# A decoder layer on one core: first-layer rows from a transposed input, the second layer's head product moved into the attention steps, and reordered cross-attention rounds

## The chip, the cores and the metric

The kernel runs on one core of a Trainium2 chip. The metric is the device time of one execution in microseconds; before the change it was taken in three runs.

## The reference

The input is x with 2 x 1024 rows of 256 numbers. Cut to what matters:

```python
h = x + global_latent_attn(rmsnorm(x, n1))   # layer 0: causal, keys and values through a latent of 64
a = h + local_gqa_attn(rmsnorm(h, n2))       # layer 1: causal, window of 64; 16 heads, 4 key heads, head size 16
x = layernorm(x + a)
x = layernorm(x + cross_attn(x, ctx))        # 77 context rows per batch, 16 heads
x = layernorm(x + moe(x))                    # router over 8 experts, top 2, SwiGLU of width 1024
```

Both attention layers rotate queries and keys (rope) and normalise each head; each batch of 1024 rows attends to itself.

## The kernel before

The 2048 rows are 16 tiles of 128 rows. The work has four stages, one behind the other on every engine: loads and first projections; 19 attention steps; 21 cross-attention rounds; routing and 23 expert blocks of 256 rows, with the output.

**Attention steps.** Lists that are worked out when the program is built set the order. `MOMENTS` is a sequence of moments; step `s` has at least eight of them, and the numbers `k` from 0 to 7 name its eighths. In step s the scores and values of layer 0, tile s, and of layer 1, tile s-3 (`LOCAL`), are computed in halves, one at each moment. The rest of a tile is bound to moments by name. Layer 0, tile s+3, goes through ten stages (`FRONT[0]` to `FRONT[9]`): PE turns the rows (`rows0_turn`, a pair of transposes into `ps_x`, bank 6 of PSUM), DVE copies them (`rows_out`), PE projects them to queries, keys and values (`project`, into bank 7), ACT copies the result (`raw_out`), DVE, POOL and ACT rotate and normalise, DVE splits queries and keys into two 16-bit parts (`split`), and SP issues two DMA transposes (`turn_stacks`) whose result the scores read. The first three tiles pass through these stages ahead of step 0 (`PRELUDE`). For tile s-1 of layer 0 the step also holds the turn of its heads (`heads0_turn`, k=2), their product with the output weights (`heads0_product`, k=4, bank 7), the add to the rows (`residual`, k=5), the turn of the new rows (`rows1_turn`, k=6) and, in the next step, the projection for layer 1. Every engine runs its instructions in this order; a wait holds everything behind it on its engine. The heads of layer 1 are normalised into `OA` and stay there until the rounds. In step 18 PE computes keys and values of the context (`context`, lines 1308 and 1312) and DVE evacuates them (lines 948 to 961).

SP issues every load first, in the order of lines 404 to 430, and the DMA transposes behind them.

**Cross-attention rounds.** Round i holds one stage each of several tiles: of tile i the turn of layer 1's heads (`heads_turn`), the product with the output weights (`heads_product`, line 1466), the add (`attended`), the statistics and the normalised rows (`rows`, line 1038); of tile i-1 turn and query product (line 1481); of tile i-2 scores (1493), masking (1046), maximum, difference and exponential; of tile i-3 the turn of the probabilities in two halves (1505), each copied by ACT (682), values (1515), and the turn of the result (1523); of tile i-4 turn and output product, called the mixed product (1538), its add (1073), statistics, and a root worked out by ACT and POOL; of tile i-5 the turn and the router product (1553). The scores write banks 0 to 3, and the mixed product bank 3:

```python
ps_cq, ps_cwo = PS[:, 1, 0:D], PS[:, 3, 0:D]
...
if t >= MIX - 1:
    pe.wait_ge(s_oxe, t - MIX + 2)
    pe.wait_ge(s_x2, t - MIX + 2)
```

So the scores of a round wait for DVE's add of the mixed product before them (`s_x2`).

## Time and profile before

| | |
|---|---|
| runs | 1037.06, 1039.85, 1042.66 us, median 1039.85 |
| profiled execution | 1041.13 us, span 1039.3 us |
| busy share of the span | PE 84%, DVE 63%, ACT 56%, POOL 35% |
| mean granted clock of PE | 0.939 of 2.4 GHz |
| chain that ended last | PE 70%, ACT 10%, DVE 9%, issue 5%, DMA 4% |

PE stands for TensorE (PEld its weight loads), DVE for VectorE, ACT for ScalarE, POOL for GpSimd and SP for the engine that issues transfers; L12 is line 12 of the kernel. Shares over the whole span mix stages with different limits, so the stages have to be read one by one. A float32 matmul appears in the trace as two records, so x4 is two instructions of the program. `[0.61 <-DVE X L1073]` says that the engine was idle for 0.61 us before the instruction, until DVE's instruction of line 1073 had ended.

### The profile page before, as it was taken

The page shows a single profiled execution, that of the slowest core. Times are in us where ns is not written, and L with a number is a line of the kernel's source. Part 1 is how long each engine was busy: PE and PEld are TensorE (multiplying, and loading weights), DVE is VectorE, ACT ScalarE, POOL GpSimd, SP SyncE. Part 2 cuts the span into 40 slices and gives each one's busy share as a digit, 9 for nine tenths or more (in the row PEclk, how much of TensorE's full clock was granted, in tenths as well). Part 3 has the DMA queues.
Part 4 walks back from the last instruction along what each step waited for, and adds up shares of the span by engine and source line. Part 5 has one row for each costly group of instructions (what it writes and reads, how often), then busy time and mean ns, then how long its engine had stood idle before and what let it go on. Part 6 is the DMA issues. An engine that isn't in the chain of part 4 may idle for free.

```text
span 1039.3 us, 20125 instructions
## 1 busy us (share of the span) xinstructions
PE 876.7 (84%) x7356; PEld 657.7 (63%) x7356; DVE 659.8 (63%) x1203; ACT 585.4 (56%) x853; POOL 366.5 (35%) x629
## 2 busy tenths in 40 slices
PE   4679999799998688888873189999999999999990
PEld 2233333333333366666652189999999999999990
DVE  3666665776535467776744966676767576767633
ACT  1356787466785235555540255656566665757533
POOL 3454343554223124333300232434344434343321
PEclk9999999999999769999995589999999999999995
DMA  9321221131201000000003457575766666676515
GB/s 271 62 46 37 41 45 34 37 57 37 42 17 31 16 1 2 21 2 21 1 22 106 164 213 228 173 232 189 227 197 220 204 200 219 189 234 179 155 22 172
DMA packets 87735, 113.41 MB, mean 109 GB/s; under 512 B 57963, under 2 KB 77112, under 8 KB 78840
## 3 DMA queue, kind: packets, MB, share of 16 engines
q1 hardware_dynamic: 78840, 100.52, 31.3%
q0 software_dynamic: 8832, 12.06, 6.4%
q8 instruction: 38, 0.62, 0.2%
q14 instruction: 25, 0.20, 0.1%
HBM read 87.53 MB, written 12.45 MB: 96 GB/s over the span
## 4 chain that ended last, share of the span: by engine, by line
PE 70%; ACT 10%; DVE 9%; issue 5%; DMA 4%; POOL 1%; SPq 1%; ACTq 0%; DVEq 0%; POOLq 0%
PE PS L1601 12%; PE PS L1603 12%; PE PS L1602 12%; PE PS L1419 6%; PE PS L1351 5%; ACT PF L660 3%; PE PS L1396 3%; PE PS L1505 3%; PE PS L1466 2%; PE PS L1390 2%; ACT CPT L682 2%; PE PS L1538 2%; PE PS L1515 2%; PE PS L1371 2%; PE PS L1426 1%
## 5 line engine op out<-in xcount | busy, mean ns | idle before, releaser
L1601 PE MATMUL PS<-XH,WH 128*128 128x256 f32 x736 | 212.1, 288 | 1.7 <-DVE XL L1244 1.4
L660 ACT ACTIVATE PF<-PS 128x1024 f32<-128x1024 f32 x190 | 185.1, 1024 | 44.6 <-PE PS L1396 44.5
L1603 PE MATMUL PS<-XH,WL 128*128 128x256 f32 x736 | 210.0, 285 | 0.0
L1602 PE MATMUL PS<-XL,WH 128*128 128x256 f32 x736 | 209.9, 285 | 0.0
L1240 DVE TENSOR_TENSOR WL<-RAWW,WH 128x2048 fp32r<-128x2048 f32 x69 | 157.8, 2288 | 28.3 <-ACT WH L765 28.3
L1601 PEld LDWEIGHTS PS<-XH,WH 128*128 128x128 f32 x736 | 142.9, 194 | 2.3 <-DVE XL L1244 1.8
L1602 PEld LDWEIGHTS PS<-XL,WH 128*128 128x128 f32 x736 | 143.1, 194 | 0.0
L1603 PEld LDWEIGHTS PS<-XH,WL 128*128 128x128 f32 x736 | 142.9, 194 | 0.0
L765 ACT CAST WH<-RAWW 128x2048 fp32r<-128x2048 f32 x69 | 131.3, 1903 | 16.6 <-DMA RAWW<-in_experts 16.6
L612 POOL DMA_INDIRECT YA<-EO,NOW x46 | 91.6, 1992 | 129.0 <-DMA YA<-EO,NOW 69.6
L776 ACT ACTIVATE SG<-PS 128x512 f32<-128x512 f32 x92 | 55.1, 598 | 117.2 <-PE PS L1603 116.2
L1252 DVE TENSOR_TENSOR HF<-SG,PS 128x512 f32<-128x512 f32 x92 | 62.9, 684 | 85.3 <-ACT SG L776 85.3
L1419 PE MATMUL PS<-PF,VF 128*32 128x512 f32 (+1 forms) x816 | 103.5, 581 | 4.4 <-ACT PF L660 4.4
L1601 PE MATMUL PS<-WH,HH 128*128 128x256 f32 x368 | 104.1, 283 | 0.0
L1602 PE MATMUL PS<-WL,HH 128*128 128x256 f32 x368 | 104.1, 283 | 0.0
L1603 PE MATMUL PS<-WH,HL 128*128 128x256 f32 x368 | 104.1, 283 | 0.0
L1396 PE MATMUL PS<-QT,KT 64*128 64x256 f16 (+1 forms) x816 | 72.2, 270 | 9.1 <-ACT PF L660 8.8
L784 ACT CAST HH<-HF 128x512 fp32r<-128x512 f32 x92 | 57.1, 621 | 37.4 <-DVE HF L1252 37.4
L1259 DVE TENSOR_TENSOR HL<-HF,HH 128x512 fp32r<-128x512 f32 x92 | 63.5, 691 | 17.8 <-ACT HH L784 17.8
L1601 PEld LDWEIGHTS PS<-WH,HH 128*128 128x128 f32 x368 | 70.7, 192 | 0.0
L1602 PEld LDWEIGHTS PS<-WL,HH 128*128 128x128 f32 x368 | 70.7, 192 | 0.0
L1603 PEld LDWEIGHTS PS<-WH,HL 128*128 128x128 f32 x368 | 70.7, 192 | 0.0
(205 smaller groups left out, 1508.6 us busy)
## 6 DMA issues: line engine op xcount, KB each, us to landing
RAWW<-in_experts SPq DMA_DIRECT2D x69, 1024.0 KB, 5.0
XD<-X SPq DMA_DIRECT2D x4, 512.0 KB, 3.0
YA<-X SPq DMA_DIRECT2D x4, 512.0 KB, 5.3
X<-YA SPq DMA_DIRECT2D x8, 256.0 KB, 4.9
out<-X SPq DMA_DIRECT2D x8, 256.0 KB, 2.1
X<-in_x SPq DMA_DIRECT2D x1, 1024.0 KB, 8.3
hide<-in_hides SPq DMA_DIRECT2D x1, 800.0 KB, 5.2
X<-in_x SPq DMA_DIRECT2D x1, 768.0 KB, 7.1
```

The lines of the kernel that those rows point to most:

```text
L612: pool.indirect_dma_start(YA[:, :], bass.IndirectOffsetOnAxis(NOW[:, 1, par, a:a + 1], 0), EO[:, par, a, :], None, compute_op=ALU.add).the ...
L660: act.activation(PF[:, n % GSLOTS], ps_s[:, n % GBANKS].rearrange("p e n -> p (e n)"), ACT.Exp, scale=SCALE).then_inc(s_gexp, 1)
L765: act.copy(WH[par][:, w, :], RAWW[:, w, :]).then_inc(s_wh, 1)
L784: act.copy(HH[par][:, 2 * q:2 * q + 2, :], HF[:, q % 2]).then_inc(s_hh, 1)
L1240: dve.tensor_tensor(WL[par][:, w, :], RAWW[:, w, :], WH[par][:, w, :].bitcast(F32), ALU.subtract).then_inc(s_wlo, 1)
L1252: dve.tensor_tensor(HF[:, q % 2], SG[:, q % 2], PS[:, 2 * (q % 2):2 * (q % 2) + 2, BLK:2 * BLK], ALU.mult).then_inc(s_hm, 1)
L1259: dve.tensor_tensor(HL[par][:, 2 * q:2 * q + 2, :], HF[:, q % 2], HH[par][:, 2 * q:2 * q + 2, :].bitcast(F32), ALU.subtract).then_inc(s_hl, 1)
L1396: last = pe.matmul(ps_s[:, n % GBANKS, e, at:at + 2 * w], KT[l][rows, g, keys:keys + P], QT[l][rows, g * 2:g * 2 + 2, queries:queries + w] ...
L1419: last = pe.matmul(into, VF[l][:, k % RING if l else k, g, :], p, start=first, stop=final, skip_group_check=True)
L1601: pe.matmul(into, hs, hm, start=start, stop=False, skip_group_check=True)
L1602: pe.matmul(into, hs, lm, start=False, stop=False, skip_group_check=True)
L1603: return pe.matmul(into, ls, hm, start=False, stop=stop, skip_group_check=True)
```

## The change

- The host also passes the input transposed (`xT`). `XT0` holds all of it, and the projections of layer 0 read it directly: `rows0_turn` and its copy are gone, `FRONT` begins two moments earlier, and SP has three more loads (2 MB). The first group of loads, on which the first projection waits, holds the key and value weights, the norm, the query weights and the first part of `xT`; rope and hide follow behind the first rows.
- The turn and product of layer 1's heads move from round i into the step behind that of the tile (`heads1_turn` at k=4, `heads1_product` at k=6, `heads_in` and `attended` on DVE at k=5 and 7), through `ps_x` and `ps_w`, the banks 6 and 7 that the steps use already; only tile 15 stays in the rounds. `OA` shrinks to a ring of four tiles. The next second-layer projection waits for `s_x1`, the add of `attended`.
- `split` becomes two parts: `rotated` (rotation, head norm, values) runs an eighth earlier than before, and `split` is what remains.
- `context` moves from step 18 to step 17; two of its memsets and the scaling of the mask go to step 1.
- In the rounds the mixed product goes to bank 7 and the scores' wait for `s_x2` goes; the router product moves one round later (`LOGITS`, 22 rounds in all); on PE the turn of tile i-4 comes ahead of the values and the query product behind them; ACT and DVE follow, and the roots of the first norm are worked out one tile ahead.

The diff, cut:

```diff
-EIGHTHS, STAGES, APART = 8, 10, 3
-PRELUDE = APART * (AHEAD - 1) + STAGES // 2 + 1
+EIGHTHS, FIRST, STAGES, APART = 8, 2, 10, 3
+PRELUDE = APART * (AHEAD - 1) + STAGES // 2 + 1 - FIRST
...
-    return APART * t + stage if t < AHEAD else EIGHTH[t - AHEAD + stage // EIGHTHS, stage % EIGHTHS]
+    return max(0, APART * t + stage - FIRST) if t < AHEAD else EIGHTH[t - AHEAD + stage // EIGHTHS, stage % EIGHTHS]
...
+QUERY, SCORE, PROBS, MIX, ROUTE, LOGITS = 1, 2, 3, 4, 5, 6
...
-        OA = mb("OA", [P, NT, D])
+        OA = mb("OA", [P, RING, D])
+        AT = mb("AT", [P, 2, DC, P])
...
-        XT = eb("XT", [P, 2, 2, DC, P])
+        XT0 = eb("XT0", [P, DC, T])
+        XT1 = eb("XT1", [P, 2, DC, P])
...
-        ps_xm, ps_oxt, ps_at, ps_rt = (PS[:, a, b:b + D].rearrange("p (c n) -> p c n", c=DC)
-                                       for a, b in ((0, 0), (2, 0), (7, 0), (7, D)))
-        ps_cq, ps_cwo = PS[:, 1, 0:D], PS[:, 3, 0:D]
-        ps_wo = PS[:, 7, 0:D]
+        ps_xm, ps_oxt, ps_rt = (PS[:, a, b:b + D].rearrange("p (c n) -> p c n", c=DC)
+                                for a, b in ((0, 0), (2, 0), (7, D)))
+        ps_cq, ps_cwo = PS[:, 1, 0:D], PS[:, 7, 0:D]
...
-            sp.dma_start(X[:, 0:2, :], xv[:, 0:2, :]).then_inc(s_load[0], 16)
-            sp.dma_start(identF[:], ident).then_inc(s_load[0], 16)
             sp.dma_start(kvd_sb[:], kvdT).then_inc(s_load[1], 16)
             sp.dma_start(kvup_sb[:], kvup).then_inc(s_load[1], 16)
             sp.dma_start(nw[:, 0, :], n1).then_inc(s_load[1], 16)
             sp.dma_start(W[0][:, :, 0:D], wq0.rearrange("(c p) n -> p c n", p=P)).then_inc(s_load[1], 16)
-            sp.dma_start(rope_sb[:], rope).then_inc(s_load[1], 16)
-            sp.dma_start(hide[:], hides).then_inc(s_load[1], 16)
+            sp.dma_start(XT0[:, :, 0:2 * P], xTv[:, :, 0:2 * P]).then_inc(s_load[1], 16)
+            sp.dma_start(X[:, 0:2, :], xv[:, 0:2, :]).then_inc(s_load[0], 16)
+            sp.dma_start(identF[:], ident).then_inc(s_load[0], 16)
+            sp.dma_start(rope_sb[:], rope).then_inc(s_load[5], 16)
+            sp.dma_start(hide[:], hides).then_inc(s_load[5], 16)
+            sp.dma_start(XT0[:, :, 2 * P:8 * P], xTv[:, :, 2 * P:8 * P]).then_inc(s_load[2], 16)
...
+            sp.dma_start(XT0[:, :, 8 * P:T], xTv[:, :, 8 * P:T]).then_inc(s_load[3], 16)
...
-            for i in range(NT + ROUTE):
+            roots(0, 0)
+            for i in range(NT + LOGITS):
+                if i + 1 < NT:
+                    roots(0, i + 1)
                 if i < NT:
-                    roots(0, i)
                     output_bias(i)
                 if 0 <= i - MIX < NT:
                     roots(1, i - MIX)
...
-            for i in range(NT + ROUTE):
+            guesses(0, 0)
+            for i in range(NT + LOGITS):
                 at = lambda late: 0 <= i - late < NT
                 if at(PROBS):
                     probs_out(i - PROBS, 0)
-                if at(0):
-                    guesses(0, i)
+                if i + 1 < NT:
+                    guesses(0, i + 1)
                 if at(QUERY):
                     rows_out(i - QUERY)
                 if at(PROBS):
                     probs_out(i - PROBS, 1)
                 if at(ROUTE):
                     routed_out(i - ROUTE)
+                if at(MIX):
+                    mixed_out(i - MIX)
+                if at(PROBS):
+                    heads_out(i - PROBS)
                 if at(QUERY):
                     queries(i - QUERY)
-                if at(PROBS):
-                    heads_out(i - PROBS)
-                if at(MIX):
-                    mixed_out(i - MIX)
                 if at(SCORE):
...
-            def rows_out(l, t):
-
-                dve.wait_ge(s_xt[l], t + 1)
+            def rows_out(t):
+
+                dve.wait_ge(s_xt, t + 1)
                 if t >= 2:
-                    dve.wait_ge(s_proj[l], t - 1)
-                dve.tensor_copy(XT[:, l, t % 2], ps_x).then_inc(s_xte[l], 1)
+                    dve.wait_ge(s_proj[1], t - 1)
+                dve.tensor_copy(XT1[:, t % 2], ps_x).then_inc(s_xte, 1)
...
-            def split(l, t):
+            def rotated(l, t):
...
+            def split(l, t):
+                a = t % 2
...
-                into = OA[:, t, :] if l else OA0[:, t % 2, :]
+                if l and t >= RING:
+                    dve.wait_ge(s_at, t - RING + 1)
+                into = OA[:, t % RING, :] if l else OA0[:, t % 2, :]
...
+            def heads_in(t):
+
+                dve.wait_ge(s_at, t + 1)
+                if t >= 2:
+                    dve.wait_ge(s_wo, t - 1)
+                dve.tensor_copy(AT[:, t % 2], ps_x).then_inc(s_ate, 1)
+
+            def statistics_of(n, t):
+
+                dve.bn_stats(ST[:, t, :], X[:, t, :]).then_inc(s_stat2[n], 1)
+                dve.wait_ge(s_stat2[n], t + 1)
+                dve.bn_aggr(MV[:, t, :], ST[:, t, :]).then_inc(s_var[n], 1)
+
+            def attended(t):
+
+                dve.wait_ge(s_wo, t + 1)
+                dve.wait_ge(s_x0a, t + 1)
+                dve.tensor_tensor(X[:, t, :], X[:, t, :], ps_w, ALU.add).then_inc(s_x1, 1)
+                dve.wait_ge(s_x1, t + 1)
+                statistics_of(0, t)
+
+            def context_constants():
+
+                dve.wait_ge(s_cload, NCLOAD)
+                dve.memset(VX[:, :, HD + 1:VC32], 0.0)
+                dve.memset(VX[:, :, HD:HD + 1], 1.0)
+                dve.tensor_scalar(MF[:], MF[:], FMAX, None, ALU.mult)
...
+                if k == 5 and is_tile(s - AFTER - 1):
+                    rotated(1, s - AFTER - 1)
                 if k == 6 and is_tile(s - AFTER - 1):
                     split(1, s - AFTER - 1)
                 if k == 7 and is_tile(s - AFTER):
-                    rows_out(1, s - AFTER)
-                if k == 3 and s == NT + AFTER + 1:
+                    rows_out(s - AFTER)
+                if m in FRONT[7]:
+                    rotated(0, FRONT[7][m])
+                if k == 5 and 0 <= s - LOCAL - 1 < NT - 1:
+                    heads_in(s - LOCAL - 1)
+                if k == 7 and 0 <= s - LOCAL - 1 < NT - 1:
+                    attended(s - LOCAL - 1)
+                if k == 1 and s == 1:
+                    context_constants()
+                if k == 3 and s == NT + AFTER:
                     context()
...
-            for i in range(NT + ROUTE):
+            for i in range(NT + LOGITS):
                 at = lambda late: 0 <= i - late < NT
-                if at(0):
-                    heads_in(i)
                 if at(SCORE):
                     masked(i - SCORE)
+                if at(LOGITS):
+                    logits(i - LOGITS)
                 if at(ROUTE):
                     kept(i - ROUTE)
-                if at(0):
-                    attended(i)
                 if at(SCORE):
                     maximum(i - SCORE)
                     below_maximum(i - SCORE)
                 if at(0):
                     rows(i)
-                if at(ROUTE):
-                    logits(i - ROUTE)
+                if i == 0:
+                    heads_in(NT - 1)
+                if i == 1:
+                    attended(NT - 1)
...
+                pe.wait_ge(s_x1, NT - LOCAL)
...
-            def rows0_turn(t):
-
-                if t in (0, 2, 8):
-                    group = {0: 0, 2: 2, 8: 3}[t]
-                    pe.wait_ge(s_load[group], 16 * (2 if group == 0 else 1))
-                if t:
-                    pe.wait_ge(s_xte[0], t)
-                if t - AHEAD - AFTER > 0:
-                    pe.wait_ge(s_xte[1], t - AHEAD - AFTER)
-                turned(X[:, t, :], ps_x, s_xt[0])
...
+                    if t >= LOCAL:
+                        pe.wait_ge(s_x1, t - LOCAL + 1)
                 for c in range(DC):
-                    last = pe.matmul(ps_p, XT[:, l, t % 2, c, :], W[l][:, c, :], start=(c == 0), stop=(c == DC - 1))
+                    rows = XT1[:, t % 2, c, :] if l else XT0[:, c, t * P:(t + 1) * P]
...
+            def heads1_turn(t):
+
+                pe.wait_ge(s_gnorm, TILE_NO[1, t] + 1)
+                pe.wait_ge(s_hate, min(t + LOCAL + 1, NT))
+                pe.wait_ge(s_xte, min(t + LOCAL, NT))
+                if t:
+                    pe.wait_ge(s_ate, t)
+                if t == NT - LOCAL:
+                    pe.wait_ge(s_ckb, 1)
+                turned(OA[:, t % RING, :], ps_x, s_at)
+
+            def heads1_product(t):
+
+                pe.wait_ge(s_ate, t + 1)
+                pe.wait_ge(s_res, min(t + LOCAL + 1, NT))
+                pe.wait_ge(s_raw[1], min(t + LOCAL, NT))
+                if t:
+                    pe.wait_ge(s_x1, t)
+                for c in range(DC):
+                    last = pe.matmul(ps_w, AT[:, t % 2, c, :], WO[1][:, c, :], start=(c == 0), stop=(c == DC - 1))
+                last.then_inc(s_wo, 1)
...
-                if m in FRONT[0]:
-                    rows0_turn(FRONT[0][m])
...
-                if k == 2 and s == NT + AFTER + 1:
+                if k == 2 and s == NT + AFTER:
                     context()
-
-            def heads_turn(t):
-
-                if t == 0:
-                    pe.wait_ge(s_gnorm, len(TILES))
-                if t > ROUTE:
-                    pe.wait_ge(s_rle, t - ROUTE)
-                elif t:
-                    pe.wait_ge(s_x1, t)
-                turned(OA[:, t, :], ps_at, s_at)
-
-            def heads_product(t):
-
-                pe.wait_ge(s_ate, t + 1)
-                for c in range(DC):
-                    last = pe.matmul(ps_wo, AT[:, t % 2, c, :], WO[1][:, c, :], start=(c == 0), stop=(c == DC - 1))
-                last.then_inc(s_wo, 1)
+                if k == 4 and 0 <= s - LOCAL - 1 < NT - 1:
+                    heads1_turn(s - LOCAL - 1)
+                if k == 6 and 0 <= s - LOCAL - 1 < NT - 1:
+                    heads1_product(s - LOCAL - 1)
...
-                    pe.wait_ge(s_x2, t - MIX + 2)
...
+                if t == 0:
+                    pe.wait_ge(s_ate, NT)
+                else:
                     pe.wait_ge(s_ox, t)
                 for h in range(H):
                     j = h % G
             def mixed_product(t):
 
                 pe.wait_ge(s_oxe, t + 1)
-                if t:
+                if t == 0:
+                    pe.wait_ge(s_x1, NT)
+                else:
                     pe.wait_ge(s_x2, t)
+                    pe.wait_ge(s_rte, t)
+                if t >= LOGITS - MIX:
+                    pe.wait_ge(s_rle, t - (LOGITS - MIX) + 1)
...
+                pe.wait_ge(s_x2, min(t + LOGITS - MIX, NT))
...
+            pe.wait_ge(s_gnorm, len(TILES))
+            for i in range(NT + LOGITS):
                 at = lambda late: 0 <= i - late < NT
-                if at(0):
-                    heads_turn(i)
+                if i == 0:
+                    heads1_turn(NT - 1)
                 if at(SCORE):
                     cross_scores(i - SCORE)
-                if at(0):
-                    heads_product(i)
                 if at(PROBS):
                     probs_turn(i - PROBS, 0)
+                if at(LOGITS):
+                    router_product(i - LOGITS)
                 if at(QUERY):
                     rows_turn(i - QUERY)
+                if i == 1:
+                    heads1_product(NT - 1)
                 if at(PROBS):
                     probs_turn(i - PROBS, 1)
                 if at(ROUTE):
                     router_turn(i - ROUTE)
+                if at(MIX):
+                    mixed_turn(i - MIX)
+                if at(PROBS):
+                    cross_values(i - PROBS)
                 if at(QUERY):
                     query_product(i - QUERY)
...
-        "x": a["x"].reshape(T, D),
+        "x": a["x"].reshape(T, D), "xT": a["x"].reshape(T, D).T,
```

Three places show what moves in the instruction streams. PE, one whole steady round behind the mixed product, before (OA are heads of layer 1, XS normalised rows, CPX and CPT probabilities before and after their turn, X rows for the router, OX and CT results of the cross attention):

```order
L1318 MATMUL PS<-identF,OA 128x128 x2
L1493 MATMUL PS<-KZ,QG 128x154 x8
L1466 MATMUL PS<-WO,AT 128x256 x2
L1505 MATMUL PS<-identF,CPX 77x128 x8
L1318 MATMUL PS<-identF,XS 128x128 x2
L1505 MATMUL PS<-identF,CPX 77x128 x8
L1318 MATMUL PS<-identF,X 128x128 x2
L1481 MATMUL PS<-XM,WX 128x128 x4
L1553 MATMUL PS<-RW,RT 128x8 x2
L1515 MATMUL PS<-CPT,VX 32x128 x16
L1318 MATMUL PS<-identF,OX 128x128 x2
L1523 MATMUL PS<-identF,CT 128x128 x4
```

And now, up to the next mixed product:

```order
L1529 MATMUL PS<-KZ,QG 128x154 x8
L1541 MATMUL PS<-identF,CPX 77x128 x8
L1596 MATMUL PS<-RW,RT 128x8 x2
L1349 MATMUL PS<-identF,XS 128x128 x2
L1541 MATMUL PS<-identF,CPX 77x128 x8
L1349 MATMUL PS<-identF,X 128x128 x2
L1349 MATMUL PS<-identF,OX 128x128 x2
L1553 MATMUL PS<-CPT,VX 32x128 x16
L1518 MATMUL PS<-XM,WX 128x128 x4
L1561 MATMUL PS<-identF,CT 128x128 x4
L1581 MATMUL PS<-WX,OXT 128x256 x2
```

The turn of OA and the product with WO are gone, the router product stands ahead of the turn of XS, and the turn of OX and the values stand ahead of the query product.

DVE, the last tile's rotation and split (R, RN, VF, QS, KS) and the context (KB, VX, KZ) near the end of the steps, before:

```order
L884 TENSOR_TENSOR R<-R 128x320
L889 TENSOR_TENSOR RN<-R,rn 128x320
L893 TENSOR_SCALAR VF<-RAW,rn 128x4x16
L901 CAST QS<-RN 128x16x32
L902 CAST KS<-RN 128x16x16
L904 TENSOR_TENSOR QS<-RN,QS 128x16x16
L905 TENSOR_TENSOR KS<-RN,KS 128x16x16
L929 COPY OT<-PS 128x512
L935 RECIPROCAL OD<-PS 128x16
L940 TENSOR_TENSOR OA<-PS,OD 128x4x4x16
L948 TENSOR_SCALAR KB<-PS,xb 128x154 x2
```

And now:

```order
L993 TENSOR_SCALAR KB<-PS,xb 128x154 x2
L995 TENSOR_TENSOR VX<-PS,BV 77x16x16 x2
L1001 TENSOR_TENSOR KZ<-KB,small_sb 128x154 x4
L895 TENSOR_TENSOR R<-R 128x320
L900 TENSOR_TENSOR RN<-R,rn 128x320
L904 TENSOR_SCALAR VF<-RAW,rn 128x4x16
L965 COPY AT<-PS 128x256
L916 CAST QS<-RN 128x16x32
L917 CAST KS<-RN 128x16x16
L919 TENSOR_TENSOR QS<-RN,QS 128x16x16
L920 TENSOR_TENSOR KS<-RN,KS 128x16x16
```

The context has come ahead of the last tile's rotation and split, and the copy of a tile of heads (AT) stands between the two.

## Rows read from the trace of the kernel before

**Rows 1.** Windows; columns: stretch, us, busy us of PE, PEld, DVE, ACT, POOL, PEclk, DMA, GB/s
```profile
0.00:29.60 29.60, 11.44 (x22) 5.64 (x22) 13.01 (x36) 5.07 (x13) 12.16 (x34) 1.00 0.87 252
29.60:354.10 324.50, 288.73 (x2358) 110.13 (x2359) 199.11 (x526) 215.37 (x306) 127.11 (x282) 0.97 0.21 39
354.10:561.70 207.60, 159.08 (x1536) 126.83 (x1536) 129.30 (x240) 96.31 (x208) 59.96 (x176) 0.90 0.03 11
```

**Rows 2.** Waits of PE from 60 to 340 us: total us, times, longest
```profile
PE PS L1396 <- ACT PF L660: 8.8, 15, 1.6
```

**Rows 3.** Timeline inside attention steps 9 and 10: start us, us, engine, line, op
```profile
216.87 1.13 PE L1371 MATMUL PS<-WO,AT 128*128 128x256 f32 x4
...
223.27 0.41 DVE L854 COPY XT<-PS 128x256 f32<-128x256 f32 x1
...
223.75 1.56 PE L1351 MATMUL PS<-W,XT 128*128 128x384 f32 x4
```

**Rows 4.** Timeline of the start (SPq is SP issuing transfers)
```profile
12.74 2.92 PE L1351 MATMUL PS<-W,XT 128*128 128x384 f32 x4 [1.05 <-DVE XT L854]
...
22.47 0.44 SPq L430 DMA_DIRECT2D RW<-in_router  x1
...
25.11 1.30 SPq L438 DMA_TRANSPOSE KT<-KS  x1
...
29.62 0.64 PE L1390 MATMUL PS<-hide 64*64 64x512 f16 x4 [6.08 <-DMA QT<-QS]
```

**Rows 5.** Timeline of the last two attention steps
```profile
341.05 0.89 DVE L905 TENSOR_TENSOR KS<-RN,KS 128x256 f16<-128x256 f32 x1
...
344.52 1.22 PE L1308 MATMUL PS<-ctx_sb,WX 128*128 128x154 f32 x8
...
347.39 0.41 PE L1390 MATMUL PS<-hide 64*64 64x512 f16 x4
...
349.45 1.01 DVE L958 TENSOR_TENSOR KZ<-KB,small_sb 128x154 f32<-128x154 f32 x4
...
354.12 0.41 PE L1318 MATMUL PS<-identF,OA 128*128 128x128 f32 x2 [0.90 <-DVE OA L940]
```

**Rows 6.** Timeline of cross rounds 15 and 16
```profile
504.39 1.03 PE L1538 MATMUL PS<-WX,OXT 128*128 128x256 f32 x4
...
515.32 1.03 PE L1538 MATMUL PS<-WX,OXT 128*128 128x256 f32 x4
...
516.96 0.81 PE L1493 MATMUL PS<-KZ,QG 32*128 32x154 f32 x16 [0.61 <-DVE X L1073]
...
517.69 1.10 PE L1505 MATMUL PS<-identF,CPX 128*77 128x128 f32 x8
517.82 1.44 DVE L1046 TENSOR_TENSOR CLG<-PS,MF 128x1232 f32<-128x1232 f32 x1 [0.33 <-PE PS L1493]
...
519.41 0.41 PE L1318 MATMUL PS<-identF,XS 128*128 128x128 f32 x2 [0.62 <-DVE CLG L1046]
...
521.02 1.01 ACT L682 COPY CPT<-PS 77x1024 f32<-77x1024 f32 x1 [0.80 <-PE PS L1505]
...
522.90 1.08 PE L1515 MATMUL PS<-CPT,VX 77*32 77x128 f32 x32
...
525.18 1.03 PE L1538 MATMUL PS<-WX,OXT 128*128 128x256 f32 x4
```

**Rows 7.** Timeline of the first cross rounds
```profile
359.87 2.08 PE L1466 MATMUL PS<-WO,AT 128*128 128x256 f32 x4 [2.43 <-DVE AT L1017]
...
363.96 2.08 PE L1481 MATMUL PS<-XM,WX 128*128 128x128 f32 x8 [1.59 <-ACT XM L687]
...
377.26 1.92 PE L1505 MATMUL PS<-identF,CPX 128*77 128x128 f32 x8
```

**Rows 8.** Windows late in the cross rounds, columns as in rows 1
```profile
510.00:530.00 20.00, 15.78 (x180) 12.65 (x181) 13.41 (x22) 11.61 (x24) 4.74 (x15) 1.00 0.08 27
530.00:540.00 10.00, 6.88 (x64) 5.49 (x62) 4.12 (x8) 4.66 (x8) 0.81 (x5) 0.83 0.01 2
```

69 lines of the change are left out of this document (26 added, 43 removed).

## The prediction

> **What bounds the kernel now.** I read the views in this order: the windows, to split the span; PE's waits inside the longest stretch; then timelines of one place of each kind. In the windows [rows 1] the reader sees that the attention steps take 324.5 us with PE busy for 288.7 of them, and the cross-attention rounds 207.6 us with PE busy for only 159.1. The waits say the same of the steps: the longest kind of wait, PE for an exponential of ACT, costs 8.8 us in 280 [rows 2]. So whatever PE gets to do inside a step is paid nearly in full, and a step is a poor place to hide work. The rounds are different. Round 15, which still turns and multiplies the second layer's heads, takes 10.93 us from one mixed product to the next (504.39 to 515.32); round 16, without heads, takes 9.86 (to 525.18) [rows 6]. That second figure is still far from PE's own work: PE waits 0.61 us for DVE's add of the mixed product, which reads the bank the scores write into, and 0.62 for DVE's masked logits. The rounds are a chain over three engines, and order and banks set its length. The expert blocks behind them are not touched.
>
> **Start.** The first projection starts at 12.74, having waited for DVE's copy [rows 4]. Now it needs no turn and no copy, and its loads stand ahead of the large rope and hide tables, so I expect it some 3 to 4 us earlier. That gains nothing by itself, because the first scores wait for the DMA transposes of tile 0, which SP issues after all of its loads. The last load is issued at 22.47, the first transpose at 25.11, and the scores start at 29.62 [rows 4]. One issue takes 0.44 us, so 27 of them would take 12 us; that SP is busy until 22.9 says that full queues hold it back. The change adds 2.1 MB (the transposed input) to these loads. The stretch moved 252 GB/s in the mean [rows 1], at which they take 8.3 us; the lower bound is 0, if the queues swallow them. I take 5.5 to 6, since part of the mean is the idle time before the first bytes. SP is then free at about 28.7, and the first transpose goes out 3.6 us late, with those of tile 1 right behind it, which were late before. Some is caught up, so I charge **+3**. Steps 0 to 3 lose four turns of layer 0 on PE, at 0.4 us each (a pair of transposes: 0.41) [rows 5]: **-1.5**.
>
> **Attention steps 4 to 15.** Each gets one second-layer turn (0.4) and one output product. The same product of layer 0 occupies PE for 1.13 us [rows 3], about 1.0 from its start to that of the next instruction: +1.4. Steps 4 to 12 lose the layer-0 turn, -0.4. DVE exchanges one copy for another and gets the add and the statistics. The next second-layer projection now waits for this add, since both use bank 7. Before, it started at 223.75, 0.48 after the start of the copy it waits for, at 223.27 [rows 3]; now the rotation of tile s+3 and the add stand between copy and projection on DVE, about 1.6 us, while PE arrives 1.4 later because of its own new work. So a new stall of 0.2 takes the place of that of the layer-0 projection on its copy, about as long. Nine steps at +1.0 and three at +1.4 are 13.2. Part of it fills the waits for exponentials; I take a third of 8.8 off: **+10**. Bounds: +5 if all those waits are filled, +30 if the add is late by another 1.5 us in each step.
>
> **Steps 16 to 18.** The context products move from step 18 to step 17. Before, they stood ahead of the last tile's scores (344.52 to 347.39) [rows 5], while that tile's DMA transposes ran, begun when its split ended at 341.94: they cost about 1 us. Now PE does them about 8 us earlier, and DVE evacuates them (to 350.46 before, 2.4 us without the constants that left) ahead of the last tile's rotation and split. DVE first waits for PE's 2.9 us of products. I put the split's end at 345.6 instead of 341.9. From a first transpose to the scores it takes 4.5 us, as at the start (25.11 to 29.62) [rows 4], so scores start at 350.1 instead of 347.39, +2.7. The heads product and the statistics of tile 14 then stand in the last tile's values and turn, +1.3: **+4**. What is late next is the last turn of the loop (354.12) [rows 5]. The steps as a whole: +3 - 1.5 + 10 + 4 = **+15.5**.
>
> **First rounds.** From the loop's first turn (354.12) to the first query product (363.96) lie 9.84 us [rows 5, 7]: turn, copy, product, add, statistics and root of tile 0. Nearly all of that is now done in the steps; the query product needs the normalised rows, a turn, a copy, and waits for one heads product of 2.08 (tile 15's), 3.2 us in all: -6.6. From there to the first turn of probabilities (377.26) lie 13.3 us with two more products of 2.08 in between [rows 7]; without them, and with their adds partly beside other work, -2.9. **-9.5**.
>
> **Thirteen rounds**, from 377.26 to 517.69, 140.4 us [rows 6, 7]. I start from round 16, the old order without heads, 9.86. (a) The mixed product moves to bank 7, so the scores no longer wait for DVE's add; the masking then starts behind the statistics on DVE rather than behind the scores, and DVE was idle for 0.33 there: -0.33, passed on through the wait of the next turn. (b) The second copy of probabilities ends at 522.03 but its reader starts at 522.90, because query and router product stand between. Now only two turns do: -0.87. (c) From there to the mixed product lay 2.28 us, with a wait for ACT's copy; the query product (2.08 at half clock, so 1.05) now fills that wait, and with the turn of heads behind it I get 2.56: +0.3. That is 9.0 a round, 117 us: **-23.4**. DVE then works 6.5 us of the 9 and ACT as much; exponentials end just before PE needs them, which is the next thing to be late. Bounds 8.5 and 9.9.
>
> **Tail.** Rounds 16 and 17 gain 0.9 each; the router product of tile 14 leaves the path to the last mixed product, 0.8; the 22nd round holds only what stood at the end of the 21st: **-2.5**.
>
> **Sum.** -9.5 - 23.4 - 2.5 + 15.5 = -19.9. The profiled execution took 1041.1 us (its span 1039.3), so 1021.2; it stands 1.3 over the median of the three runs, 1039.9. I forecast **1020 us**.
>
> **Clock.** Late in the rounds the granted clock is 1.00 from 510 to 530, when round 16 already has no heads product, and 0.83 from 530 to 540, when queries and scores have ended too [rows 8]. So the loss of the heads products alone did not bring the clock down there. The Trainium skill speaks against this change: its page "TensorE: Matmul & The Clock Gate", in Part 4 on PE-mode transpose, says that transposes do not count as busy work for the clock. By that rule the rounds, left with a larger share of turns, could fall to 1.2 GHz, and the sum would be that of the fourth rival; the trace agrees only for the rounds behind 530.
>
> **Rivals.**
> 1. The steps absorb the gain. The add behind the rotation on DVE makes each projection wait 1.2 us more than I charge: 12 x 1.3 = +16, 1036 us. For it: DVE and PE meet there within 0.5 us already [rows 3]. Against: DVE is busy for 199 of 324 us [rows 1].
> 2. SP is not held back (deep queues), or later steps catch up fully: the start gives back 3 us and more, and early waits for copies are gone: about 1012.
> 3. The rounds stay at 9.9 us, because a stage that I see beside PE (statistics, guess, root and the exponential on ACT) closes the chain: 13 x 0.9 = +12, 1032 us.
> 4. Slower than before: the clock in the rounds. PE works about 7.8 us in round 16 (15.78 of 20) [rows 8]; the lower level costs a factor of 1.84 (2.08 against 1.13 for the same product) [rows 3, 7], so such a round takes 14 us instead of 9, +5. From four such rounds on the change loses; with all sixteen it is 1020 + 80 = 1100. Against it stands round 16.
> 5. The change does not do what it says: the transposed input saves nothing and only the start is worse (bound +8). That lies inside the range of the forecast, as the rounds carry the gain.
>
> **Chances.** The forecast (with 1009 to 1030 of its own) 0.64; rival 1 0.13; rival 2 0.10; rival 3 0.08; rival 4 0.05. The range takes in rivals 1 to 3: 1008 to 1036. A measurement of this kernel can tell about 0.5% from no change, 5 us, so faster means below 1034.6. All of the forecast and of rivals 2 and 3 lie there, and a fifth of rival 1: faster 0.86, the same 0.08, slower 0.06.
>
> **What would show it.** First scores at 33 instead of 29.6, with SP issuing loads until 28 or later; no wait of a layer-0 projection for a copy; the loop of rounds beginning near 370; 9.0 us between mixed products, with PE's clock at 1.00; rounds ending near 542. I am wrong if a steady round is over 9.9, if the rounds begin after 380, or if the clock falls before the last queries.

## The result and the profile after

The changed kernel took 1013.69 us (median of four runs, 1011.63 to 1015.15) against 1040.19 for the kernel before on the same chip (1037.06 to 1042.66): a ratio of 0.9745, 95% interval 0.9712 to 0.9778. The profiled execution has a span of 1010.8 us, against 1039.3. First the windows of the changed kernel, cut at the first scores, at the first turn of the rounds' loop and at the end of the last logits:

```profile
0.00:35.70 35.70, 9.97 (x16) 4.46 (x17) 13.56 (x39) 5.07 (x13) 13.51 (x39) 0.84 0.95 271
35.70:370.40 334.70, 298.40 (x2423) 118.02 (x2423) 210.65 (x568) 216.49 (x312) 128.95 (x286) 0.98 0.22 37
370.40:531.50 161.10, 128.43 (x1446) 106.65 (x1446) 108.39 (x179) 96.20 (x202) 42.65 (x166) 0.94 0.04 14
531.50:1010.80 479.30, 417.43 (x3440) 415.13 (x3440) 318.59 (x403) 268.46 (x326) 170.64 (x138) 0.93 0.61 190
```

Beside [rows 1]: the start is 6.1 us longer, the steps 10.2, the rounds 46.5 shorter (207.6 to 161.1), the rest 1.7 longer (the kernels below, but the two with work added there, have 477.1 to 478.9: scatter). The whole, stage by stage:

| from, to | before | after | difference | predicted |
|---|---|---|---|---|
| start to the loop's first turn | 354.1 | 370.4 | +16.2 | +15.5 |
| to the first turn of probabilities | 23.1 | 10.3 | -12.9 | -9.5 |
| thirteen rounds | 140.4 | 114.1 | -26.4 | -23.4 |
| to the end of the last logits | 44.0 | 36.8 | -7.2 | -2.5 |

**Start.** SP's queue and PE, beside [rows 4]:

```profile
30.07 0.44 SPq L434 DMA_DIRECT2D RW<-in_router  x1
30.55 1.29 SPq L442 DMA_TRANSPOSE KT<-KS  x1
```
```profile
9.16 2.90 PE L1379 MATMUL PS<-W,XT 128*128 128x384 f32 x4 [1.76 <-DVE W L1011]
...
35.72 0.64 PE L1441 MATMUL PS<-hide 64*64 64x512 f16 x4 [15.44 <-DMA QT<-QS]
```

The first projection is 3.6 us earlier, as foreseen. Then PE waits 15.44 us for the DMA transposes, the first of which goes out behind the last load, 5.4 us later than before; the scores start 6.1 us later.

**End of the steps**, beside [rows 5] (all engines, selected rows from 347 us on):

```profile
347.81 1.29 PE L1339 MATMUL PS<-ctx_sb,WX 128*128 128x154 f32 x8 [0.52 <-issue]
...
350.94 0.66 DVE L993 TENSOR_SCALAR KB<-PS,xb 128x154 f32<-128x154 f32 x2 [1.61 <-PE PS L1343]
...
353.21 0.48 DVE L895 TENSOR_TENSOR R<-R 128x320 f32<-128x320 f32 x1
...
355.63 0.90 DVE L920 TENSOR_TENSOR KS<-RN,KS 128x256 f16<-128x256 f32 x1
...
361.06 0.41 PE L1441 MATMUL PS<-hide 64*64 64x512 f16 x4 [2.23 <-DMA QT<-QS]
```

DVE waits for the context products, evacuates them, and only then rotates and splits the last tile (split's end 356.53), whose scores wait for their transposes.

**A steady round**, PE and DVE, beside [rows 6]:

```profile
441.79 1.03 PE L1581 MATMUL PS<-WX,OXT 128*128 128x256 f32 x4
442.75 0.81 PE L1529 MATMUL PS<-KZ,QG 32*128 32x154 f32 x16
443.49 1.10 PE L1541 MATMUL PS<-identF,CPX 128*77 128x128 f32 x8
...
445.44 0.41 PE L1349 MATMUL PS<-identF,XS 128*128 128x128 f32 x2 [0.51 <-DVE CLG L1076]
445.69 1.09 PE L1541 MATMUL PS<-identF,CPX 128*77 128x128 f32 x8
...
447.88 1.08 PE L1553 MATMUL PS<-CPT,VX 77*32 77x128 f32 x32 [0.66 <-ACT CPT L690]
448.89 1.16 PE L1518 MATMUL PS<-XM,WX 128*128 128x128 f32 x8
449.88 0.60 PE L1561 MATMUL PS<-identF,CT 128*128 128x128 f32 x4
450.32 0.38 PE L1581 MATMUL PS<-WX,OXT 128*128 128x256 f32 x1
```
```profile
442.86 0.42 DVE L1103 TENSOR_TENSOR X<-X,PS 128x256 f32<-128x256 f32 x1
...
443.87 1.42 DVE L1076 TENSOR_TENSOR CLG<-PS,MF 128x1232 f32<-128x1232 f32 x1
```

A round takes 8.53 us (441.79 to 450.32), not 9.0. The second turn of probabilities (445.69) ends two strands from the mixed product that are nearly equal: add, statistics and masking on DVE with the turn of rows (which waits 0.51), and scores, first turn of probabilities and ACT's copy of it (to 445.63). Behind it come the second copy, values, query product and turn of heads.

### The profile page after: what moved, and what is told of

It is laid out like the page before. It is cut to its first block, busy times and chain, and to the rows that moved or that the text cites. A ratio compares the mean times of both kernels' runs of the same rounds, so it can differ in the third digit from the quotient of the medians.

```text
span 1010.8 us, 20154 instructions
## 1 busy us (share of the span) xinstructions
PE 854.2 (85%) x7324; PEld 644.3 (64%) x7324; DVE 651.2 (64%) x1187; ACT 586.2 (58%) x853; POOL 355.7 (35%) x629
## 4 chain that ended last, share of the span: by engine, by line
PE 69%; DVE 10%; ACT 8%; issue 4%; DMA 3%; SPq 3%; POOL 1%; DVEq 0%; ACTq 0%; POOLq 0%
PE PS L1645 13%; PE PS L1647 13%; PE PS L1646 13%; PE PS L1470 6%; PE PS L1379 4%; PE PS L1447 4%; ACT PF L668 3%; PE PS L1441 2%; ACT CPT L690 2%; PE PS L1541 2%; DVE CLG L1076 2%; PE PS L1518 2%; PE PS L1553 2%; PE PS L1398 2%; PE PS L1581 2%
## 5 line engine op out<-in xcount | busy, mean ns | idle before, releaser
L1270 DVE TENSOR_TENSOR WL<-RAWW,WH 128x2048 fp32r<-128x2048 f32 x69 | 157.8, 2288 | 28.1 <-ACT WH L774 28.1
```

The source lines that it names most:

```text
L1270: dve.tensor_tensor(WL[par][:, w, :], RAWW[:, w, :], WH[par][:, w, :].bitcast(F32), ALU.subtract).then_inc(s_wlo, 1)
```

## The experiments

Ratios are to the kernel before, run beside each; the changed kernel stands at 0.9745, and 0.001 is about 1 us. "Loop" is the start of the loop's first turn, 370.37 in the changed kernel. Of each kernel one execution was traced, so a difference between two traces can hold scatter of the clock as well as the edit.

### Late loads

```diff
                     turn_stacks(0, FRONT[9][m])
+                    if FRONT[9][m] == 2:
+                        late_rows()        # the last group of xT and x
+                        late_constants()   # the 13 loads that count in s_cload
```

> Against the changed kernel: the last two row loads and the thirteen loads of the cross-attention constants are issued behind the DMA transposes of tile 2. Theory (SP's queues hold the transposes back): the split of tile 0 is ready at about 21.6 us, so its transposes go out at 22 to 26 instead of 30.6, and the first scores start at 27 to 30 instead of 35.7. Of the 6.1 us that the changed kernel's start is late, only 2.1 were left at step 4, so I expect the total to fall by 2 to 4 us, and the loop of rounds to begin near 367. Rival A (the transposes are slow because the same DMA engines still carry data, not because of their issue): first scores stay at 33 or later, total unchanged within 1 us. Rival B (the start passes through in full): total falls by 6 or more. Rival C: the loads collide with the first steps and the gain is given back, total unchanged, with first scores early.

Ratio 0.9775 (0.9750 to 0.9799), 3 us over the changed kernel with intervals that overlap, though the first scores start at 26.2. The loop is at 374.19, 3.8 later; 2.0 of that lie in steps 2 and 9, with falls of the clock to 0.83. The 9.5 us at the first scores are lost in one wait of PE, which goes back to one of DVE:

```profile
52.26 2.04 PE L1404 MATMUL PS<-WO,AT 128*128 128x256 f32 x4 [10.72 <-DVE AT L934]
```
```profile
50.65 0.46 DVE L990 MEMSET VX<- 77x480 f32 x1 [10.48 <-DMA RW<-in_router]
```

DVE's memset needs none of the loaded data; the wait in front of it, for the mask behind it, held up everything else. Moved from step 1 to step 3:

```diff
-                if k == 1 and s == 1:
+                if k == 1 and s == 3:
                     context_constants()
```

> Against the changed kernel, and the late loads mended: in the first try the first scores came at 26.2 us, 9.5 earlier, but DVE then waited in step 1 for the constants of the cross-attention (memsets and mask scaling), and PE's output product of tile 0 waited 10.72 for DVE. Here DVE's work on these constants moves from step 1 to step 3. Theory (the start passes through to the end of the steps, since the kernel with turned rows kept 4.5 of its 6.4 us): the loop of rounds begins near 362 instead of 370.4, total down by 7 to 9 us. Rival A (early steps wait for weights or rows of tiles 8 and up, or for transposes queued behind the late loads): total down by 0 to 3. Rival B (the start is caught up in steps 0 to 3 anyway, as I read the changed kernel at first): total down by 2 to 4.

Ratio 0.9674 (0.9653 to 0.9696), loop at 361.07, 9.3 earlier. SP issues the first transpose at 21.57, and PE starts the scores:

```profile
26.15 0.64 PE L1447 MATMUL PS<-hide 64*64 64x512 f16 x4 [5.96 <-DMA QT<-QS]
```

So of 9.6 us at the first scores, 9.3 arrive at the end of the steps: a late start of this size is not caught up, against my first reading. Small differences are: seven kernels of this document have the same code up to the rounds (the changed one and those from "Mixed product in bank 3" on, without the last), and their scores start anywhere from 34.1 to 36.6, but their output products of tile 2 from 80.6 to 81.3.

### Context products back in step 18

```diff
-                if k == 2 and s == NT + AFTER:
+                if k == 2 and s == NT + AFTER + 1:
                     context()
```

(DVE's part and two semaphore counts follow.)

> Against the changed kernel: the context products and their evacuation go back from step 17 to step 18, all else stays. Theory (they delay the last tile's rotation and split on DVE): from the layer-0 output product of tile 15 to the loop's first turn it takes 28.0 to 29.0 us instead of 31.15, and the total falls by 2 to 3 us. Rival A (the same work costs the same in either place): within 1 us of the changed kernel. Rival B (in step 18 it stands between the last tile's values and what is now also there, the heads product of tile 14): total rises by 1 to 2 us.

Ratio 0.9725 (0.9699 to 0.9751). From the output product of tile 15 (340.39) to the loop (368.52) 28.1 us instead of 31.15. The traces show 3.0 us, as the theory had it; the 2 us by the timed runs have intervals that overlap, so they show it only weakly.

### Turned rows: the transposed input undone

```diff
-            sp.dma_start(XT0[:, :, 8 * P:T], xTv[:, :, 8 * P:T]).then_inc(s_load[3], 16)
...
+                dve.tensor_copy(XT0[:, :, t * P:(t + 1) * P], ps_x).then_inc(s_xte0, 1)
...
+                if m in FRONT[0]:
+                    rows0_turn(FRONT[0][m])
```

> Against the changed kernel: the transposed input is not loaded; PE turns each tile of layer 0 into bank 6 and DVE copies it, as before the change, at the same places of the steps. Theory: without 2.1 MB of loads the first scores start at 29 to 31 us instead of 35.7, of which about 2 are left at step 4; each of the 13 turns that lie behind the start costs PE 0.4 us, 5.2 in all. Total: 5 - 2 = 3 us slower than the changed kernel, loop of rounds at 373 to 374. Rival A (turns are covered by other waits, the transposed input only makes the start late): 2 us faster than the changed kernel. Rival B (the waits for DVE's copy come back too): 6 or more slower.

Ratio 0.9742 (0.9714 to 0.9770): no difference from the changed kernel. Without the 2.1 MB SP issues its last load at 23.98 instead of 30.07, and the scores start at 29.23 instead of 35.72; the loop is at 365.91 instead of 370.37. So from scores to loop the thirteen turns cost 2.0 us, where I had 0.4 for each: 1.1 up to the output product of tile 3 (four turns), 0.9 for the nine behind it. PE's waits between 60 and 340 us show where they went, in this kernel and then in the changed one:

```profile
PE PS L1463 <- ACT PF L667: 8.7, 15, 1.6
...
PE PS L1457 <- ACT PF L667: 2.9, 9, 0.7
```
```profile
PE PS L1447 <- ACT PF L668: 9.6, 15, 1.6
PE PS L1441 <- ACT PF L668: 4.5, 11, 1.3
```

The kernel with turns waits 2.5 us less for exponentials (11.6 against 14.1). Nine turns at 0.4 are 3.6, so some two thirds of their time fills such waits.

### The second layer's heads left out of the steps

```diff
-                dve.tensor_tensor(X[:, t, :], X[:, t, :], ps_w, ALU.add).then_inc(s_x1, 1)
+                dve.tensor_tensor(X[:, t, :], X[:, t, :], ps_w if t == NT - 1 else OA[:, t % RING, :], ALU.add).then_inc(s_x1, 1)
...
-                    heads_in(s - LOCAL - 1)
...
-                    heads1_turn(s - LOCAL - 1)
...
-                    heads1_product(s - LOCAL - 1)
```

> This kernel leaves out the turn, the copy and the output product of the second layer's heads for tiles 0 to 14; their rows get the heads themselves added, so the output differs, and add and statistics stay on DVE. Against the changed kernel, theory (PE pays for nearly all that it is given in a step): 12 steps at 1.0 to 1.1 and 2 to 3 us in the last steps, so the loop begins 14 to 16 us earlier, near 355, and the total falls by as much. Rival A (the other half of the rise is DVE's and the waits': the add that the next projection waits for, still there): the loop begins only 6 to 8 us earlier. Rival B (PE pays for the work in full, 1.4 us in each of 15 steps): 21 us.

Ratio 0.9683 (0.9655 to 0.9711), 6 us; loop at 367.57, only 2.8 earlier. But the traced execution took 1008.23 us, 3 more than the median of its five, and it lost 3.3 us before any of its code differs: the output product of tile 2 starts at 84.10 instead of 80.80. Counted from there the loop comes 6.1 earlier.

The distance between output products of layer 0 says more. In steps 4 to 7 each is shorter by 1.1 us (21.8 to 20.7 and 21.5 to 20.4 in the first two), in steps 12 to 15 by 1.1 to 1.2, and in steps 10 and 11 by 0.3 to 0.4; but in steps 8 and 9 they grow by 1.1 and 1.6. The windows of these (PE alone: busy time, granted clock, DMA share, GB/s), this kernel first, then the changed one:

```profile
190.00:200.00 10.00, 6.56 (x40) 0.83 0.27 53
...
210.00:220.00 10.00, 7.38 (x30) 0.66 0.43 80
```
```profile
190.00:200.00 10.00, 7.41 (x57) 1.00 0.21 40
...
210.00:220.00 10.00, 7.33 (x52) 1.00 0.41 79
```

The granted clock falls there. The kernel before, which also has no heads in its steps, shows the same (upper two lines); but so does the kernel with late loads as first tried, which has them (lower line):

```profile
190.00:200.00 10.00, 9.70 (x67) 0.86 0.38 69
200.00:210.00 10.00, 7.51 (x47) 0.83 0.21 39
```
```profile
210.00:220.00 10.00, 7.83 (x50) 0.83 0.27 53
```

That is the only fall below 1.00 between 90 and 340 us in the twelve traces with heads in the steps, against two in each of the two without. So it goes with the missing work, but one execution of each does not show that the missing work is its cause. What is shown: the moved work costs 1.1 us in each of eight steps with the clock at 1.00 in both (in steps 10 and 11 only 0.3 to 0.4, which I haven't traced). From step 3 on the loop came 6.1 us earlier, near what rival A said (6 to 8), but not by its mechanism: most steps pay nearly in full, and in two the clock takes the gain back.

### Mixed product in bank 3

```diff
-        ps_cq, ps_cwo = PS[:, 1, 0:D], PS[:, 7, 0:D]
+        ps_cq, ps_cwo = PS[:, 1, 0:D], PS[:, 3, 0:D]
...
+                    pe.wait_ge(s_x2, t - MIX + 2)
```

> Against the changed kernel: the mixed product writes bank 3 again, and the scores of the next round wait for DVE's add of it. Theory (my term a, 0.33 a round): a steady round takes 8.9 instead of 8.53, total up by 5 us (13 to 15 rounds). Rival A (the wait was hidden behind other work in the new order): 8.5 a round, total unchanged. Rival B (the full wait of 0.61 comes back, because the masking now starts behind the scores, and PE waits for it in the turn of rows): 9.1 to 9.2, total up by 9.

Ratio 0.9849 (0.9829 to 0.9870); a round takes 9.21, so the bank is worth 0.68. PE and DVE:

```profile
448.05 0.81 PE L1530 MATMUL PS<-KZ,QG 32*128 32x154 f32 x16 [0.60 <-DVE X L1103]
...
448.91 1.44 DVE L1076 TENSOR_TENSOR CLG<-PS,MF 128x1232 f32<-128x1232 f32 x1 [0.34 <-PE PS L1530]
```
```profile
440.71 1.01 ACT L690 COPY CPT<-PS 77x1024 f32<-77x1024 f32 x1 [0.78 <-PE PS L1542]
...
441.77 0.87 PEld L1542 LDWEIGHTS PS<-identF,CPX 128*77 128x77 f32 x8 [0.31 <-ACT CPT L690]
```

The scores start 1.64 behind the mixed product (446.41) instead of 0.96. The masking shifts by only 0.4, but the first turn of probabilities stands behind the scores on PE, and the second waits for ACT's copy of the first: this strand carries the full 0.68, and the second turn of the probabilities starts 4.57 behind the mixed product instead of 3.90. The number is that of rival B, but the turn of rows is not where PE pays for it: its wait for the masking is 0.27, shorter than the 0.51 of the changed kernel.

### Query product ahead of the values

```diff
+                if at(QUERY):
+                    query_product(i - QUERY)
                 if at(MIX):
                     mixed_turn(i - MIX)
                 if at(PROBS):
                     cross_values(i - PROBS)
-                if at(QUERY):
-                    query_product(i - QUERY)
```

(ACT's copy of it moves likewise.)

> Against the changed kernel: the query product goes back ahead of the turn of the mixed heads and of the values, and ACT's copy of it ahead of the others, as before the change. Theory (my terms b and c without the router product: the query product stands on the way from the second copy of probabilities to the mixed product): 8.53 + 0.87 - 0.3 = 9.1 a round, total up by 8 us. Rival A (the copy of the probabilities covers the query product, only PE's total work counts): 8.5 to 8.7, total up by 0 to 3. Rival B (it fills a wait of PE better than behind the values): faster, 8.2.

Ratio 0.9747 (0.9721 to 0.9774), 8.53 a round, not one hundredth more. ACT and PE in this kernel:

```profile
447.20 1.01 ACT L690 COPY CPT<-PS 77x1024 f32<-77x1024 f32 x1 [0.50 <-PE PS L1541]
447.22 1.06 PE L1518 MATMUL PS<-XM,WX 128*128 128x128 f32 x8
...
448.42 1.08 PE L1553 MATMUL PS<-CPT,VX 77*32 77x128 f32 x32
...
450.21 0.66 PE L1561 MATMUL PS<-identF,CT 128*128 128x128 f32 x4 [0.71 <-ACT CT L718]
```

PE waits in two places of a round: for the copy of probabilities ahead of the values, and for the copy of heads behind them. In the changed kernel the first wait is 0.66 and the second is filled; here the second is 0.71 and the first is filled. From the end of the copy of probabilities to the mixed product it is 2.49 us in both: 0.05 and 2.44 there, 0.21 and 2.28 here. Rival A came true.

### Router product in its own round, and the old rounds

```diff
-QUERY, SCORE, PROBS, MIX, ROUTE, LOGITS = 1, 2, 3, 4, 5, 6
+QUERY, SCORE, PROBS, MIX, ROUTE, LOGITS = 1, 2, 3, 4, 5, 5
...
                     query_product(i - QUERY)
+                if at(LOGITS):
+                    router_product(i - LOGITS)
```

(DVE's copy of the logits moves likewise, and the query product stands ahead of the values.) The second kernel adds the edit of bank 3.

> The kernel with the query product ahead of the values, and besides it the router product of a tile again in the round of its turn, between query product and mixed turn (as before the change, only bank 7 is kept). With the query product alone moved a round stayed at 8.53. Theory (of the 0.87 between the second copy of probabilities and its reader before the change, 0.2 was PE's and the other 0.65 the router product with its wait for ACT's copy): 8.53 + 0.65 = 9.2 a round, total up by 8 to 10 us against the changed kernel. Rival A (the router product is as neutral as the query product; then something on DVE or ACT makes the difference): 8.5 to 8.6. Rival B (the mixed product now also waits for DVE's copy of the logits, as both lie in bank 7): over 9.4.

> The same with the mixed product in bank 3: the rounds as before the change, but without the heads' product. Theory (the parts add up: 8.53 + 0.68 for the bank + 0.65 for the router product): 9.86 a round, what round 16 of the kernel before took; total 18 to 20 us over the changed kernel. Rival (the parts overlap, and what is left lies in DVE's order or in the turn of mixed heads ahead of the values, which stay as in the changed kernel): 9.2 to 9.6.

Ratios 0.9998 (0.9968 to 1.0028) and 1.0009 (0.9991 to 1.0027): both stand where the kernel before stands. In the first, PE and ACT:

```profile
460.53 1.01 ACT L690 COPY CPT<-PS 77x1024 f32<-77x1024 f32 x1 [0.50 <-PE PS L1541]
...
461.44 0.37 ACT L732 COPY RT<-PS 128x256 f32<-128x256 f32 x1
...
461.86 0.61 PE L1596 MATMUL PS<-RW,RT 128*128 128x8 f32 x4 [0.26 <-ACT RT L732]
...
462.68 1.08 PE L1553 MATMUL PS<-CPT,VX 77*32 77x128 f32 x32
```

ACT copies the turned rows for the router only behind the copy of probabilities; so router product and mixed turn come behind it too, and the values start 1.14 after its end instead of 0.21. That is 0.93, and an undisturbed round takes 9.45 (mixed products at 405.11 and 414.56), more than the 9.2 of the theory. Rival B named over 9.4, but its mechanism does not occur: DVE's copy of the logits (462.84) is done 2.4 us before the mixed product (465.37). Later rounds alternate between 9.87 and 10.6, because the clock falls in the course of every pair:

```profile
415.00:420.00 5.00, 4.14 (x43) 3.38 (x42) 4.39 (x8) 2.72 (x8) 1.96 (x10) 1.00 0.00 2
420.00:425.00 5.00, 4.04 (x50) 3.32 (x50) 2.32 (x6) 3.48 (x7) 0.72 (x1) 0.85 0.00 0
425.00:430.00 5.00, 4.32 (x35) 2.98 (x34) 3.63 (x7) 2.06 (x6) 1.26 (x7) 0.81 0.02 3
```

The old rounds take 10.13 with the clock at 1.00 until 520, which is 8.53 + 0.68 + 0.92: at the same clock the parts add up. Over round 16 of the kernel before (9.86) it is 0.27 more, and all of it lies ahead of the values, which start 7.84 behind the mixed product instead of 7.58; from there to the next mixed product it is 2.28 in both. The mixed turn, which stood behind the values and now stands ahead of them, is the likely reason; no run moves it alone.

### Do turns hold the clock?

```diff
+            pe.wait_ge(s_rle, NT)
+            for r in range(120):
+                pe.transpose(PS[:, 6, r % 4 * P:(r % 4 + 1) * P], identF[:], identF[:])
             pe.wait_ge(s_route, NSHARES)
```

The control has `pe.matmul(..., identF[:], identF[:], start=True, stop=True)` in its place.

> The changed kernel with work added that no result needs: behind the last logits PE turns the identity 120 times in a row (pairs of 128x128, as in the rounds). PE's clock is at 0.5 to 0.6 there. If turns count as work for the clock, it rises to 1.00 within the row of turns, and one takes about 0.2 us from then on (0.33 at the lower level); total up by 5 to 20 us. If they do not count (the rule in the Trainium skill, "TensorE: Matmul & The Clock Gate", Part 4: PE-mode transpose), the clock stays at 0.50 for all of them, some 37 us.

> The same with 120 products of the identity with itself (128x128, float32), the control for the row of turns. By either theory the clock rises to 1.00 within the row. If it did not, the place would be at fault and the row of turns would tell nothing.

The two kernels took 1023.90 and 1034.04 us, in one run each. PE of the kernel with turns, and its windows (PE alone); under it the control:

```profile
535.05 16.10 PE L1632 MATMUL PS<-identF 128*128 128x128 f32 x120 [0.26 <-DVE LG L1116]
```
```profile
535.00:540.00 5.00, 4.95 (x23) 0.50 1.01 340
540.00:545.00 5.00, 5.00 (x45) 0.92 0.33 113
545.00:550.00 5.00, 5.00 (x48) 1.00 0.00 0
```
```profile
535.00:540.00 5.00, 5.00 (x40) 0.85 0.77 261
540.00:545.00 5.00, 5.00 (x47) 1.00 0.00 0
```

The clock rises from 0.50 to 1.00 within the row of turns and stays there, and 5 us then hold 48 instead of 23, or 0.10 and 0.22 us for one (I had expected 0.2 and 0.33). (A turn leaves one record and a product two, so the control lasts longer.) Turns count as work for the clock here. The rule of the Trainium skill, "TensorE: Matmul & The Clock Gate", Part 4: PE-mode transpose, does not hold for these float32 turns, and the measurement decides.

### The faster version

Late loads, mended, and the context products in step 18.

> The mended late loads together with the context products back in step 18. Theory: the two gains add, 8 and 2 to 3, about 1003 us or a ratio of 0.965 to the kernel before. Rival: they overlap nowhere but the clock gives some of it back (a dip behind the steps, as in the other kernels), 1006.

1001.64 us, ratio 0.9656 (0.9638 to 0.9675), faster than both kernels; loop at 356.21. It met the theory (1003 us, 0.965). It and the mended late loads alone (0.9674) can't be told apart by the runs; the loop is 4.9 earlier in the profiled pair, 3.0 of it the context's, and 1.5 of the rest lies in step 2, where only the other shows a fall of the clock (0.87 at 60 to 70 us).

## Why the prediction was right, and where it was not

It was right that the rounds carry the gain, and that the steps give back about 16 us. The sum was 8.6 us too small in gain by spans; these are the steps. Several terms came near by luck, and I say where.

- **Start, +3: mis-sized, and the reason was wrong.** That 2.1 MB cost 5.5 to 6 us of SP's time was right (30.07 against 23.98 without them), but the first transpose went out 5.4 us late and not 3.6, and the scores start at 35.7, not at 33. That some of it is caught up was wrong for a delay of this size: 9.6 us earlier came out as 9.3. The lost turns at 0.4 came as 1.1 us for the first four (-1.5 predicted) and 0.9 for the nine behind them (-3.6). My rival 5 holds for the transposed input: as placed, it pays for its turns with its loads.
- **Why the steps did not begin 6 us late all the same.** By step 3 the changed kernel is behind the one before by only 2.1 us, so +1.5 for start and turns was near, but not by its terms. Of the 4.0 in between, 1.5 lie in step 2 and go with the clock: from the output product of tile 1 to that of tile 2 it takes 17.50 before, 16.02 in the changed kernel, and 17.46 in the trace of the old rounds, whose code is the changed kernel's up to there. The rest I haven't traced.
- **Steps 4 to 15, +10:** from the output product of tile 3 to that of tile 15 it is +9.0, the right number and partly luck. Nine of the twelve steps are longer by 0.9 to 1.2 us (9.3 in all); steps 8, 9 and 10 by 0.1, -0.7 and 0.3, since there the kernel before was at a clock of 0.86 and 0.83 and the changed one at 1.00. I had taken 3 us off for waits that are filled; about as much came off through the clock, which I had not seen.
- **Steps 16 to 18, +4:** +5.15, by the mechanism given (split's end to scores 4.53, as in [rows 4]). The context's place is 3.0 of it, where I had 2.7.
- **First rounds, -9.5:** -12.9. From the loop's first turn to the first query product it is now 1.9 us and not 3.2, and from there to the first turn of probabilities 8.4 and not 10.4. Part is the clock, which I had not counted: it was 0.50 from 360 to 370 in the kernel before and is 0.95 from 370 to 380 now. That is partly luck, since from the loop's first turn to the first turn of probabilities the other traces take 10.2 to 12.5 us, and the two slowest (turned rows, no heads in the steps) have a clock of 0.67 from 370 to 380.
- **Thirteen rounds, -23.4:** -26.4, near in size from wrong terms. Eleven of the rounds take 8.53 and not 9.0; the first two take 11.33 and 8.87, at a clock that is still low (0.67 from 380 to 390), which I had not counted. (a) The bank is 0.68, not 0.33: I followed only the strand over DVE's masking, not that over the turn and copy of the probabilities, which the late scores hold up in full. (b) I gave 0.87 to the query and router products standing between the copy and its reader. The router product alone is 0.92, through ACT's order; the query product is 0. (c) With the query product behind it, the way from values to mixed product is 0.16 longer (2.44 instead of 2.28), not 0.3, and what it leaves ahead of the values gives the same 0.16 back: nothing in all. Ahead of the values another 0.27 is lost, most likely to the mixed turn that now stands there, a term I did not have. Together 9.86 - 0.68 - 0.92 + 0.27 = 8.53. The exponential is not what comes late next.
- **Tail, -2.5: mis-sized.** I took the tail before at face value, but its rounds ran partly at the lower clock: mixed products 10.27 us apart, 1.92 each. Now rounds 17 and 18 take 8.37 and 8.15 and their mixed products 1.03:

```profile
510.00:520.00 10.00, 6.60 (x72) 5.43 (x71) 3.83 (x11) 4.00 (x8) 0.97 (x5) 1.00 0.00 1
```

- **Rivals.** The projections wait for the add only three times between 60 and 340 us, 2.7 in all and not 1.3 in each of twelve steps: rival 1 did not come, nor did 2 and 3, though the time is near rival 2's 1012: SP was held back. Nor rival 4: the clock is 1.00 from 400 to 520, and the row of turns says that its rule was no ground for it. But the danger was real: the kernel with the router product in its own round, all else new but the place of the query product, loses its whole gain, 0.8 us a round of it to the clock.
- **Chances.** The parts given for "faster" (0.64, 0.10, 0.08 and a fifth of 0.13) add up to 0.85, not to 0.86.

The old rounds, with heads moved and input transposed, are no faster than the kernel before. So moving the heads gains nothing by itself here. (That kernel also has the late start and the context's place, which the faster version shows to be worth 9.3 and 3.0 us, and the 0.27 a round.) What the changed kernel gains over it comes from the bank and the order in the rounds: 0.0264 of ratio, 27 us. The traces show 25 of them between the loop's first turn and the last logits (186.5 against 161.3), a part through the clock, which with the old rounds is 0.50 to 0.59 from 525 to 540, with three mixed products still to come.

## What to carry to other kernels

Work moved into a stage where PE hardly waits is paid there: the heads took 1.07 us of a round (10.93 against 9.86) and take 1.1 us of a step. In the stage where PE waits, look for what it waits for, and try each order and bank alone, since equal-looking changes were worth 0.92, 0.68 and 0 us a round, and one most likely cost 0.27. A load costs what stands behind it in its issuer's queue: put bulk loads behind the first small transfers that the critical path needs, and then look on every engine for waits on them that come too early. And read the granted clock window by window before believing a difference per step.

## What the runs showed of the hardware that was not expected

- A row of float32 turns alone brought the granted clock from 0.50 over 0.92 to 1.00, as products did.
- The same code does not get the same clock in every execution: in step 2 it took 16.02 us at 1.00 in one trace and 17.46 at 0.92 in another.
- In the two kernels without heads in the steps the clock fell between 190 and 220 us (to 0.83 and 0.66), and in one of twelve with them. Whether PE's work of 1.1 us a step is the reason stays open.
- In rounds of 9.45 us the clock fell in the course of every pair, in rounds of 8.53 and of 10.13 it stayed at 1.00 up to 520 us. Why stays open.
- The granted clock of the first windows does not tell how long products take: the first two projections take 2.90 and 2.92 us in the changed kernel, and 2.90 and 1.56 in the faster version, and the windows from 0 to 20 us read 1.00 in both.
